# Last stage: the low part of the gates ahead of the copy of the logits and of the normalisation

### Which function is being tuned?

```python
x = x + _L1_ffn_ref(_layernorm(x, axis=-1), L1_ffn_Wg, L1_ffn_We, L1_ffn_be)

def _L1_ffn_ref(hidden_states, Wg, We, be):      # TOP_K = 2, E = 8
    x = hidden_states.reshape(T, H)              # T = 2048, H = 256
    probs = softmax(x @ Wg)
    top_vals, top_idx = top_k(probs, TOP_K)
    gates = top_vals / sum(top_vals)
    expert_out = einsum('th,ehd->etd', x, We) + be[:, None, :]
    return sum of gates * expert_out over the two chosen experts
```

### Which lines change?

The subtraction that writes the low part of the gates of tile n, with its wait for ScalarE's write of the high part, moves up in VectorE's program: from behind the copy of the logits of tile n+1 and the normalisation of tile n+2 to ahead of both. Nothing else is changed.

```diff
                 if isinstance(i, int) and n == 1:
                     dve.wait_ge(sD["rstd"], 5)
+                if live(i, u):
+                    wait(dve, sD["gT_sb"], n + 1)
+                    nc.vector.tensor_tensor(gst[2 * GROW:2 * GROW + E, u, :], ps[0:E, 6, 0:P], gst[0:E, u, :], ALU.subtract).then_inc(sD["gates_lo"], 1)
                 if ahead:
                     wait(dve, sD["lg_ps"], n + 2)
                     link(nc.vector.tensor_copy(lt[:, v], ps[:, 5, 0:E]))
@@
                     normalise4(i, u + 2)
                 elif ahead:
                     linked()
-                if live(i, u):
-                    wait(dve, sD["gT_sb"], n + 1)
-                    nc.vector.tensor_tensor(gst[2 * GROW:2 * GROW + E, u, :], ps[0:E, 6, 0:P], gst[0:E, u, :], ALU.subtract).then_inc(sD["gates_lo"], 1)
                 if ahead:
                     link(nc.vector.max(lmax[:, v], lt[:, v]))
```

### Where does the old version spend its time?

The page is one execution under the profiler, slowest core; times in us unless marked ns, Lnnn a source line. Parts: engine busy times, 40 slices in busy tenths (PEclk is TensorE's granted clock), DMA queues, the critical chain, the costliest instruction groups (busy, mean ns, idle before and its releaser), DMA issues.

```text
span 752.5 us, 14168 instructions
## 1 busy us (share of the span) xinstructions
PE 681.8 (91%) x4276; PEld 590.5 (78%) x4277; DVE 505.9 (67%) x1287; ACT 250.4 (33%) x713; POOL 207.4 (28%) x241
## 2 busy tenths in 40 slices
PE   6699999988988999999977899999999996999997
PEld 6498989854876777777757899999999995777775
DVE  5767676646642554554568887887887875777785
ACT  1255555524342233233241333233233222233222
POOL 0601010060004322322115434435344354122121
PEclk9899999959799999999997999999999996999999
DMA  8950000012103101101130000000000000000000
GB/s 253 317 163 0 0 0 0 1 42 85 57 27 128 43 28 35 42 25 37 21 111 2 1 2 1 0 0 0 0 0 0 0 1 1 15 14 21 21 21 21
DMA packets 24416, 28.88 MB, mean 38 GB/s; under 512 B 4835, under 2 KB 22277, under 8 KB 23877
## 3 DMA queue, kind: packets, MB, share of 16 engines
q1 hardware_dynamic: 20405, 21.34, 9.2%
q0 software_dynamic: 1872, 5.11, 2.5%
q10 hardware_dynamic: 2112, 2.10, 0.9%
HBM read 24.35 MB, written 4.19 MB: 38 GB/s over the span
## 4 chain that ended last, share of the span: by engine, by line
PE 75%; DVE 11%; issue 7%; ACT 2%; DMA 2%; POOL 2%; DVEq 1%; SPq 0%; POOLq 0%; ACTq 0%
PE ps L1527 14%; PE ps L1692 10%; PE ps L1596 8%; PE ps L1618 7%; PE ps L1348 5%; PE ps L1356 5%; PE ps L1520 4%; PE ps L1377 2%; PE ps L1611 2%; PE ps L1605 2%; PE ps L1322 2%; DVE psm L1130 2%; DVE rot L1112 1%; PE ps L1338 1%; PE ps L1483 1%
## 5 line engine op out<-in xcount | busy, mean ns | idle before, releaser
L1527 PE MATMUL ps<-w,work 128*128 x468 | 122.0, 388 | 6.8 <-ACT work L661 6.5
L1019 DVE TENSOR_TENSOR work<-ps,b 128x256 f32<-128x256 f32 x117 | 49.6, 424 | 76.8 <-PE ps L1527 76.8
L1527 PEld LDWEIGHTS ps<-w,work 128*128 128x128 f32 x468 | 81.1, 192 | 18.8 <-issue 10.0
L1618 PE MATMUL ps<-krbd,rot 128*128 128x154 f32 x512 | 79.9, 300 | 9.1 <-DVE rot L1112 9.1
L1618 PEld LDWEIGHTS ps<-krbd,rot 128*128 128x128 f32 x512 | 71.4, 192 | 11.9 <-DVE rot L1112 11.9
L473 POOL DMA_INDIRECT lg_all<-xn_dram,tok_i x39 | 37.1, 952 | 154.2 <-PE ps L1520 89.2
L661 ACT ACTIVATE work<-ps 128x256 f32<-128x256 f32 x117 | 44.8, 383 | 102.7 <-PE ps L1520 102.6
L501 POOL TENSOR_TENSOR pc<-pc,pmax 128x616 f32<-128x616 f32 x32 | 38.9, 1217 | 68.5 <-DVE pmax L1124 68.5
L497 POOL TENSOR_TENSOR pc<-pc,psm 128x616 f32<-128x616 f32 x32 | 39.0, 1220 | 41.5 <-DVE psm L1132 41.5
L1596 PE MATMUL ps<-vw_hi,pcT_hi 128*128 128x256 f32 (+1 forms) x160 | 49.1, 307 | 0.0
L1214 DVE SCALAR_TENSOR_TENSOR acc<-ps,gates,acc 128x256 f32<-128x256 f32 x96 | 46.3, 482 | 2.0 <-PE ps L1692 0.3
(11 more groups left out here) (250 smaller groups left out, 1569.5 us busy)
## 6 DMA issues: line engine op xcount, KB each, us to landing
w<-in_L_ffn_w SPq DMA_DIRECT2D x6, 1024.0 KB
b<-in_L_ffn_b SPq DMA_DIRECT2D x3, 1024.0 KB, 5.2
x<-in_x ACTq DMA_DIRECT2D x4, 512.0 KB, 9.0
xn_dram<-payload SPq DMA_DIRECT2D x16, 128.0 KB, 1.7
we<-in_L_ffn_We SPq DMA_DIRECT2D x2, 1024.0 KB, 6.7
out<-y SPq DMA_DIRECT2D x16, 128.0 KB, 1.7
trig<-in_c_trig SPq DMA_DIRECT2D x1, 1024.0 KB, 10.7
b<-in_L_xattn_w_out SPq DMA_DIRECT2D x1, 1024.0 KB, 12.4
```

Of the source, the lines that this page charges most:

```text
L1019: nc.vector.tensor_tensor(h0[:, s], ps[:, s, D:2 * D], b0[:, l, bass.ds(e, 1), :].squeeze(1), ALU.add).then_inc(sB["l_sb"], 1)
L1527: last = nc.tensor.matmul(ps[:, s, D:2 * D], hT[:, s, m, :], w0[:, bass.ds(e, 1), l, m, :].squeeze(1), start=m == 0, stop=m == DK - 1)
L1618: last = nc.tensor.matmul(ps[:, g, 2 * LK * q:2 * LK * (q + 1)], rot[:, g, w, q, :], krbd[:, w, v].rearrange("p a k -> p (a k)"), start=Fa ...
```

### What were the times without the change?

| | before |
|---|---|
| median of 3 runs | 754.2 us (751.43 to 755.05) |
| the profiled execution: its time, its span | 754.33 us, 752.5 us |
| last stage, first to last matmul of the experts | 637.0 to 747 us |
| one tile in the middle of it (695.02 to 701.89 us) | 6.87 us |
| in that tile, busy: TensorE, VectorE, ScalarE, GpSimd | 6.78, 5.45, 2.14, 1.47 us |
| granted TensorE clock, 636 to 650 us, and in each 14 us from there to 748 us | 0.83, then 1.00 |

### What was predicted before the run?

The prediction took TensorE's matmuls to bound the last stage. A loss of 0.5 to 0.65 us in each of 13 tiles, 6.5 to 8.5 us on top of the kernel before, gave 761.5 us, range 758.3 to 764.5.

### What happened to the run time?

The kernel now needs 1.0% more time.

Over 20 runs each the kernel takes 764.45 us (median, 759.72 to 768.9) where the kernel before takes 757.07 us (751.3 to 760.75). The ratio is 1.0104, with a 95% interval of 1.008 to 1.0128: slower by 7.9 us (6.1 to 9.7); the two medians by themselves lie 7.4 us apart. The profiled execution took 760.32 us, its span is 758.5 us.

A forecast was written before the change was run, and what follows sets the result against it.

The forecast's parts named there:

- the sum for one tile: Last stage: copy 0.17, wait 0.30, normalisation 0.56 us behind the subtraction, then a signal to TensorE; loss 0.5 to 0.65 us.
- The subtraction cannot start earlier: VectorE: the low part started at 701.57 us, and ScalarE's writes it waits for ended at 701.54 us.
- The bias matmul, which waits for the subtraction, starts when it did: TensorE: its start would not change, and the 0.10 us gap ahead of it would stay.
- The normalised tile is late by 0.5 to 0.65 us: VectorE to TensorE: tile ready 0.51 us late for its transposes, signal about 0.14 us more; loss 0.5 to 0.65 us.
- The signal to TensorE's weight load: VectorE to TensorE: the signal behind the normalisation would take about 0.14 us more.
- The wait between copy and normalisation: VectorE: 0.30 us between copying the logits and normalising, both now behind the subtraction.
- Thirteen tiles pay: Last stage: fourteen of sixteen tiles normalise another, the first starts with slack, so 13 pay: 6.5 to 8.5 us.
- The gates come about 1 us later and stop nobody: Gates, ready at 705.53 us before, come about 1 us later; their transpose starts at 706.87 us plus the stall.
- a way to the other side: VectorE's subtraction starts earlier, the bias matmul's 0.10 us gap closes, transposes find their tile: 13 tiles give 1.3 us, 753 us.

### Why was the prediction right in its mechanism and a little short in its size?

The forecast was 761.5 us (758.3 to 764.5): from 754.2 us, 0.5 to 0.65 us more in each of 13 tiles, for which TensorE would wait for a normalised tile. The kernel took 764.45 us, at the very end of that range, and was slower than the kernel before by 7.9 us (6.1 to 9.7).

The main cause of the outcome: VectorE runs its program in order, and the change put an instruction that waits for ScalarE ahead of two that could have run, the copy of the logits and the normalisation of the tile after next. The copy started 0.65 us behind the transpose of the gates before the change, and 2.17 us behind it after. TensorE transposes that normalised tile early in each pass, and after the change it stands idle 0.46 us for it, in tile after tile. With the change in full and only those two transposes moved behind the next group of experts, the kernel took 756.84 us, 1.001 times the kernel before (0.9978 to 1.0041), where the change alone made it 1.0104 times.

The step that failed is the sum for one tile. It counted how late the normalised tile comes, and put at nothing what TensorE had done with that tile ahead of time; this measured 0.15 us, and in the loop a tile lost 0.675 us where the sum had 0.5 to 0.65.

- The subtraction cannot start earlier: right. ScalarE writes the high part of the gates behind two scaled outputs (0.82 us), and the subtraction starts 1.86 us behind the transpose of the gates after the change, 1.79 us before it. With ScalarE's write put ahead of its scaled outputs it started at 1.08 us, and the loss was gone (753.43 us, 0.9952 times the kernel before), with VectorE's order as the change has it.
- The bias matmul, which waits for the subtraction, starts when it did: nearly. It starts 2.28 us behind the transpose of the gates where it started at 2.21.
- The normalised tile is late by 0.5 to 0.65 us: the right size, in part by luck. The normalisation took 0.41 us, as the sum had it at its lower end (0.56 at the upper). The signal to TensorE's weight load took 0.05 us (normalisation's end at 705.53, load at 705.58 us) where the sum had 0.14, but the subtraction started 0.07 us later and the copy 0.03 us behind its end, so the errors cancel. By the chain of work that ended last, the transposes began 0.53 us later than before.
- The wait between copy and normalisation, 0.30 us in the sum: the size is right, the name is not. Most of it goes with two instructions in VectorE's queue (0.10 and 0.06 us), which the profile has only in the loop. Without them the normalisation started 0.03 us behind the copy, in the two tiles right ahead of the loop, and these lost 0.47 and 0.46 us; the ten in the loop lost 0.61 to 0.72 us.
- What the sum left out: with the operand late, TensorE can no longer begin with it while it still does other work. The transposes load the normalised tile as weights. Before, the load started at 702.22 us and the first transpose at 702.25 us, inside the time of the bias matmul (701.99 to 702.37 us), and the pair took 0.29 us of the chain; after the change it took 0.44. This is the term that was mis-sized: 0.53 and 0.15 make the 0.68 us of this tile, and over six tiles the loss is 0.675 us a tile, where the forecast had 0.5 to 0.65. (How the 0.68 us is split hangs on the reading: by the start of the transposes in the timeline, 2.47 us behind the transpose of the gates before and 3.12 after, 0.65 us of it is their late start.) The Trainium skill says on the page "TensorE: Matmul & The Clock Gate", section "Architectural detail: the array is 16× 32×32, not 1× 128×128", that TensorE's queue can pull weight loads ahead of matmuls in flight. The trace agrees: with the transposes put 1.4 us later their loads ran ahead again (from 703.63 us, the first transpose at 703.86 us), and the pair took 0.22 us of the chain.
- Thirteen tiles pay: right. In the two traces 13 of 15 intervals between transposes of the gates grew, 8.6 us together; the time grew by 7.9 us (6.1 to 9.7) against the forecast's 7.3.
- The gates come about 1 us later and stop nobody: right that they stop nobody. After the change they were ready 6.39 us behind the transpose of the gates where they had been at 5.75, 0.64 us later, and 1.2 us ahead of their own transpose. With the transposes of the normalised tile moved they were ready as late (6.38 us), and the loss was gone.
- The level the sum started from was low: three runs gave 754.2 us for the kernel before, twenty gave 757.07. These 2.9 us are most of what the time lies above 761.5 us. The ratio was near (1.0097 forecast, 1.0104 measured); the ratio times 757.07 us is 764.9 us, just above the range.

The forecast named a way to the other side, 753 us, in which the subtraction starts earlier, the bias matmul no longer waits, and the transposes still find their tile. It did not happen by itself. The kernel with ScalarE's write put ahead of its scaled outputs comes close to it: a tile of 6.85 us against 6.885.

### What carries over to other kernels?

Before moving an instruction up in an engine's program, look up in the timeline when the thing it waits for arrives: if that is no earlier than the instruction's own start, it gains nothing, and everything it overtakes is held back until then. Then ask for each overtaken result when its reader wants it, and add to the lateness what the reader did ahead of time while the result was early, such as loading weights (0.15 us a tile here). If the early start is really wanted, make the producer earlier (here the order of ScalarE's two jobs), or put the late result's reader later.

### What did the runs show of the hardware that was not expected?

- The normalisation takes 0.41 us after the change in every tile (median 412 ns), and took 0.55 to 0.76 us in twelve tiles of the kernel before, where it started 0.12 to 0.34 us behind the start of a subtraction of GpSimd's. In these it always ended 0.15 to 0.16 us behind GpSimd's: at 701.46 us with GpSimd's from 700.57 to 701.31, at 660.16 us with GpSimd's from 659.28 to 660.01. With ScalarE's write of the gates put ahead of its scaled outputs, the same showed on another pair: VectorE's subtraction of one column took 0.49 us where it takes 0.16, and ended at 699.41 us, with an addition of GpSimd's from 698.52 to 699.39 us. The Trainium skill, "SBUF — State Buffer", section "Who interferes with whom", says that VectorE and GpSimd share a pair of ports, and that of two instructions that both need the pair the one that issues second is blocked until the first is done. The ends of these instructions agree with that. So in the loop the moved normalisation, which no longer met GpSimd's subtraction, won back 0.15 us a tile of what its place cost.
- Twenty runs of the same kernel after the change go from 759.72 to 768.9 us, and the mean granted TensorE clock of a run goes with it: 0.952 in the fastest, 0.940 in the slowest. In all five traces the last stage has 1.00 from 650 to 740 us, so their clocks differ elsewhere: with the copy put ahead of the subtraction (0.945 in the mean) it was 0.95 in the first 150 us, and 0.98 there in the kernel before (0.953). Why the clock differs from run to run is not shown.
